# Transposes of normalized and quantized tiles on TensorE instead of DMA, and a rebuilt beginning

### What does this kernel compute?

```python
xn = _layernorm(x)                                   # x: [32768, 1024] over both batches
# recurrent layer
B = xn @ W2 + b2; C = xn @ W3 + b3                   # 16 columns each
delta = softplus(xn @ W1 + b1)
s = xn * delta * sum_n(B * C)
# quantized layer
xh = xn @ H                                          # Hadamard, 1024 x 1024
scale = max(abs(xh), axis=-1) / 7
xq = clip(round(xh / scale), -8, 7) * scale
wq = ternary(weight)                                 # per output row: -1, 0, 1 times mean(abs(row))
g = silu(xq @ wq.T)
out = x + s * g
```

### What was edited?

All tiles are turned on TensorE with the identity in Hs: the normalized tile into psO, the quantized tile (now straight from xqm) into psH; ScalarE copies both out, and the shift by 160 goes into the copy of the quantized tile. The beginning has another order on every engine, row 0 of w1 and w23 comes by broadcasting DMA, and the weight scales are computed on GpSimd.

```diff
 @block.sync
-            for t in range(4, C0 + XL):
-                sp.wait_ge(sWF[min(KC - 1, t + 1)], 16)
+            sp.wait_ge(sWF[5], 16)
+            load(4)
+            sp.wait_ge(sWF[6], 16)
+            load(5)
+            load(6)
+            sp.wait_ge(sWF[7], 16)
+            for t in range(7, C0 + XL):
                 load(t)
-            def turn_xn(t):
...
-                sp.dma_start(out=T3(xnT[t % NXT]), in_=T3(xn[t % NXN]), transpose=True).then_inc(sXNT[t % NXT], 16)
...
-                    sp.dma_start(out=T3(xqT[t % NQT]), in_=T3(xqb[t % 2]),
-                                 transpose=True).then_inc(sXQT[t % NQT], 16)
...
 @block.tensor
             def xh(t):
                 pe.wait_ge(vW, t + 1)
-                if t >= 1:
+
+                if t > TQ:
+                    pe.wait_ge(aQT, t)
+                elif t >= 1:
                     pe.wait_ge(aRD, t)
...
-            def turn_q(t, b):
-                pe.wait_ge(aSH, t + 1)
+            def turn_q(t, ps):
+                pe.wait_ge(aRD, t + 1)
                 for ic in range(KC):
                     sl = slice(ic * 128, (ic + 1) * 128)
-                    last = pe.matmul(psO[b][:, sl], xqb[t % 2][:, sl], Hs[:, 128:256], start=True, stop=True)
+                    last = pe.matmul(ps[:, sl], xqm[t % 2][:, sl], Hs[:, 128:256], start=True, stop=True)
                 last.then_inc(pQ, 1)
...
             for c in range(C0, nt + LAG):
                 if C0 < c < LT - 1:
+                    if c + 3 < nt:
+
+                        if c == 2:
+                            pe.wait_ge(aXT, TX + 1)
+                        if c >= 3:
+                            pe.wait_ge(vP, c - 2)
+                        turn_x(c + 3, (c - 1) % 2)
                     z1(c, 0)
                     z1(c, 1)
                 o3(c - LAG, 0)
+                if c + 1 < nt:
+                    turn_q(c + 1, psH)
...
                 o3(c - LAG, 1)
+                if c == C0:
+                    turn_x(TX, 1)
                 if c + F < nt:
                     xh(c + F)
...
 @block.scalar
-                ac.activation(xqT[t % NQT][:], psO[b][:], AF.Copy).then_inc(aQT, 1)
...
+                ac.activation(xqT[t % NQT][:], ps[:], AF.Copy, scale=-1.0, bias=160.0).then_inc(aQT, 1)
...
-            def shift(t):
...
             for c in range(C0, nt + LAG):
                 if LT - 1 <= c < nt:
+                    if c + 1 < nt:
+                        evac_q(c + 1, psH)
                     gate(c - LAG)
                 if c < nt:
                     exp_z(c)
-                if c + F - 1 < nt:
-                    round_q(c + F - 1)
+                if c == C0:
+                    round_q(TQ)
                 if c < nt:
                     softplus(c)
-                if c + F - 1 < nt:
-                    shift(c + F - 1)
+                if c < LT - 1:
+                    evac_q(c + 1, psH)
                 if c + F + 3 < nt:
                     log_var(c + F + 3)
                 if c < LT - 1:
                     gate_exp(c - LAG)
                 if c + F + 3 < nt:
                     inv_std(c + F + 3)
+                if c == C0:
+                    evac_x(TX, 1)
+                if c + 4 < nt:
+                    evac_x(c + 4, c % 2)
                 if c < LT - 1:
                     gate_log(c - LAG)
+                if c + F < nt:
+                    round_q(c + F)
                 if c < LT - 1:
                     gate_out(c - LAG)
...
 @block.gpsimd
+            load_xs(2)
+            g.dma_start(out=w1r[:], in_=w1_hbm[0:1, :].broadcast_to([128, DM])).then_inc(sR1, 16)
+            load_w1(0)
...
+            scales(0, 2)
             dot_scale(0)
```

More of the change, by code:

```diff
@@ L35 @@
 TQ = 2
+XA = 4
 XS = (2, 3)
@@ L67, in build_nc @@
         b23f = S("b23f", [1, 32], F32)
-        ones = S("ones", [1, 128], BF16)
+        w23r = S("w23r", [128, 32], BF16)
         w1r = S("w1r", [128, DM], BF16)
@@ L100, in build_nc @@
         xqm = [S(f"xqm{i}", [128, DM], BF16) for i in range(2)]
-        xqb = [S(f"xqb{i}", [128, DM], BF16) for i in range(2)]
         xqT = [S(f"xqT{i}", [128, DM], BF16) for i in range(NQT)]
@@ L115, in build_nc @@
         psO = [es.enter_context(nc.psum_tensor(f"psO{i}", [128, DM], F32)) for i in range(2)]
-        sHS = SEM("sHS"); sW23 = SEM("sW23"); sB1 = SEM("sB1"); sB23 = SEM("sB23")
+        sHS = SEM("sHS"); sR1 = SEM("sR1"); sR23 = SEM("sR23"); sW23 = SEM("sW23"); sB1 = SEM("sB1"); sB23 = SEM("sB23")
         sW1 = [SEM(f"sW1_{i}") for i in range(KC)]
@@ L122, in build_nc @@
         sXS = {t: SEM(f"sXS_{t}") for t in XS}
-        sXNT = [SEM(f"sXNT_{i}") for i in range(NXT)]
-        sXQT = [SEM(f"sXQT_{i}") for i in range(NQT)]
         sST = [SEM(f"sST_{i}") for i in range(NP)]
@@ L128, in build_nc @@
         pZ = SEM("pZ"); pO = SEM("pO"); pB = SEM("pB"); pH = SEM("pH"); pT = SEM("pT"); pX = SEM("pX"); pQ = SEM("pQ")
[L129 to L134, removed]
+        aXN = SEM("aXN"); aLV = SEM("aLV"); aRS = SEM("aRS"); aEZ = SEM("aEZ"); aLZ = SEM("aLZ");
+        aRD = SEM("aRD"); aEO = SEM("aEO"); aLO = SEM("aLO"); aSG = SEM("aSG"); aAB = SEM("aAB"); aTE = SEM("aTE"); aXT = SEM("aXT"); aQT = SEM("aQT")
+        vK = SEM("vK"); vSR1 = SEM("vSR1"); vSR23 = SEM("vSR23"); vCW = SEM("vCW"); vDOT = SEM("vDOT"); vU = SEM("vU"); vV = SEM("vV"); vW = SEM("vW"); vP = SEM("vP")
         vQ = SEM("vQ"); vQS = SEM("vQS"); vMX = SEM("vMX"); vNS = SEM("vNS"); vNI = SEM("vNI")
         vST = SEM("vST"); vMV = SEM("vMV"); vNM = SEM("vNM"); vD = SEM("vD")
-        vSW = SEM("vSW"); vTG = SEM("vTG")
-        gD = SEM("gD"); gON = SEM("gON"); gNM = SEM("gNM"); gNC = SEM("gNC"); gXN = SEM("gXN"); gB1 = SEM("gB1"); gB23 = SEM("gB23")
+        vTG = SEM("vTG")
+        gD = SEM("gD"); gSW = SEM("gSW"); gON = SEM("gON"); gNM = SEM("gNM"); gNC = SEM("gNC"); gXN = SEM("gXN"); gB1 = SEM("gB1"); gB23 = SEM("gB23")
         W23s3 = W23s[:].rearrange("p (c n) -> p c n", c=KC)
@@ L152, in wait_xnt @@
         def wait_xnt(eng, t):
[L154 to L164, removed]
+            eng.wait_ge(aXT, t + 1)
         block = es.enter_context(nc.Block())
@@ L181, in _ @@
             sp.dma_start(out=b1f[:], in_=b1_hbm[:]).then_inc(sB1, 16)
-            for t in range(4, C0 + XL):
-                sp.wait_ge(sWF[min(KC - 1, t + 1)], 16)
-                load(t)
-            def turn_xn(t):
-                sp.wait_ge(gXN, t - TX + 1)
-                if t >= NXT:
-                    sp.wait_ge(pZ, t - NXT + 1)
-                sp.dma_start(out=T3(xnT[t % NXT]), in_=T3(xn[t % NXN]), transpose=True).then_inc(sXNT[t % NXT], 16)
[L191 to L197, removed]
-                    sp.dma_start(out=T3(xqT[t % NQT]), in_=T3(xqb[t % 2]),
-                                 transpose=True).then_inc(sXQT[t % NQT], 16)
+            sp.wait_ge(sWF[5], 16)
[5 more added lines that the diff above has]
+            for t in range(7, C0 + XL):
+                load(t)
+            for c in range(C0, D_TAIL + 1 + LAG):
                 if c + XL < nt:
                     load(c + XL)
-                if c + F + 2 < nt:
-                    turn_xn(c + F + 2)
                 t = c - 1 - LAG
@@ L219, in _, with z1_first @@
         def _(pe):
[L220 to L227, removed]
+            def z1_first(k):
+                if k == 0:
+                    wait_xnt(pe, 0)
+                    pe.wait_ge(vDOT, 1)
+                    pe.wait_ge(gB1, 1)
+                pe.wait_ge(vSR1, 2 * k + 2)
+                for ic in (2 * k, 2 * k + 1):
                     for h in range(2):
@@ L230, in z1_first @@
                                          W1c[ic][:, h * 512:(h + 1) * 512], start=(ic == 0), stop=(ic == KC - 1))
-                last.then_inc(pZ, 1)
+                if k == KC // 2 - 1:
+                    last.then_inc(pZ, 1)
             def z1(t, h):
@@ L235, in z1 @@
                     wait_xnt(pe, t)
+                    pe.wait_ge(aEZ, t)
                 else:
@@ L248, in o3 @@
                         pe.wait_ge(aTE, KC)
-                        pe.wait_ge(aXT, TX)
-                    wait_xqt(pe, t)
+                    pe.wait_ge(aXT, min(nt, t + TX + (t > 0)))
+                    pe.wait_ge(aQT, max(TQ, t + 1))
                     if t >= 2:
@@ L288, in turn_x @@
             def turn_x(t, b):
-                pe.wait_ge(aXN, t + 1)
+                if t < XA:
+                    pe.wait_ge(aXN, t + 1)
+                else:
+                    pe.wait_ge(gXN, t - XA + 1)
                 for ic in range(KC):
@@ L293, in turn_x @@
                 last.then_inc(pX, 1)
-            def turn_q(t, b):
-                pe.wait_ge(aSH, t + 1)
+            def turn_q(t, ps):
+                pe.wait_ge(aRD, t + 1)
                 for ic in range(KC):
                     sl = slice(ic * 128, (ic + 1) * 128)
-                    last = pe.matmul(psO[b][:, sl], xqb[t % 2][:, sl], Hs[:, 128:256], start=True, stop=True)
```

(224 more changed lines are left out.)

### What does the profiler show before the change?

One profiled execution on the slowest core, in us unless ns is written; L12 is line 12 of the kernel. 1 busy time (PEld: TensorE's weight loads), 2 busy tenths in 40 slices (PEclk: granted clock), 3 DMA queues, 4 the chain that ended last, 5 costly groups with the idle time before them and its releaser, 6 DMA issues.

```text
span 295.0 us, 6525 instructions; the slowest of 8 cores (293.5 to 295.0 us)
## 1 busy us (share of the span) xinstructions
PE 261.7 (89%) x1715; PEld 136.8 (46%) x1715; DVE 262.7 (89%) x629; ACT 267.5 (91%) x327; POOL 147.6 (50%) x175
## 2 busy tenths in 40 slices
PE   0246758999999999999999999999999999999990
PEld 0135637444455444455444555444455544555430
DVE  1688988999999999999999999999999998886655
ACT  1689697799999999999999999999999999999993
POOL 8620001355555555655555555666666666533330
PEclk9999997999999999999999999999999999999996
DMA  6999985178989999899988987979899555553053
GB/s 148 275 251 216 260 244 193 37 146 213 217 161 267 179 222 246 159 232 168 244 202 191 224 203 212 215 169 234 197 223 231 139 133 134 136 173 99 23 179 142
DMA packets 73239, 55.60 MB, mean 189 GB/s; under 512 B 62579, under 2 KB 62835, under 8 KB 73204
## 3 DMA queue, kind: packets, MB, share of 16 engines
q1 hardware_dynamic: 70468, 47.79, 68.5%
q0 software_dynamic: 2736, 7.41, 10.2%
HBM read 25.37 MB, written 16.78 MB: 143 GB/s over the span
## 4 chain that ended last, share of the span: by engine, by line
PE 78%; DMA 7%; ACT 5%; DVE 3%; issue 3%; POOL 2%; DVEq 0%; ACTq 0%; POOLq 0%
PE psO L254 35%; PE psZ L239 34%; DMA W1c<-w 7%; PE psH L277 5%; PE psZ L267 2%; PE psZ L229 1%; ACT eo L433 1%; POOL W1c L771 1%; ACT lo L437 1%; POOL p L774 1%; ACT ez L423 1%; ACT sg L443 1%; DVE tlt L680 1%; ACT xqb L419 1%; PE psO L284 1%
## 5 line engine op out<-in xcount | busy, mean ns | idle before, releaser
L254 PE MATMUL psO<-ternT,xqT 128*128 128x512 bf16 x512 | 120.5, 379 | 0.6 <-DMA xqT<-xqb 0.6
L239 PE MATMUL psZ<-W1c,xnT 128*128 128x512 bf16 x496 | 112.1, 379 | 0.0
L846 POOL TENSOR_TENSOR p<-xb,p 128x1024 f32<-128x1024 f32 x30 | 70.7, 2357 | 12.9 <-DVE p L635 12.7
L254 PEld LDWEIGHTS psO<-ternT,xqT 128*128 128x128 bf16 x512 | 47.6, 97 | 54.0 <-issue 1.0
L239 PEld LDWEIGHTS psZ<-W1c,xnT 128*128 128x128 f16 x496 | 47.3, 98 | 51.7
L818 POOL TENSOR_SCALAR xn<-xb,rs,nm 128x1024 f16<-128x1024 f32 x28 | 33.5, 1195 | 54.8 <-DVE wq L581 54.7
L547 DVE BATCH_NORM_STATS2 st<-xb 128x6 f32<-128x512 f32 x64 | 40.8, 679 | 5.3 <-DMA xb<-x 5.3
L591 DVE TENSOR_REDUCE mx<-psH 128x1 f32<-128x1024 f32 x32 | 39.2, 1224 | 4.1 <-PE psH L277 4.1
L635 DVE SCALAR_TENSOR_TENSOR p<-psO,ncc,qd 128x1024 f32<-128x1024 f32 x31 | 39.6, 1279 | 0.7 <-DVE qd L628 0.7
L410 ACT ACTIVATE xqm<-psH,c,ninv 128x1024 bf16<-128x1024 f32 x32 | 38.3, 1198 | 0.0
L443 ACT ACTIVATE sg<-lo 128x1024 f16<-128x1024 f32 x31 | 32.8, 1057 | 5.0 <-ACT lo L437 0.8
(11 more groups left out here) (83 smaller groups left out, 289.1 us busy)
## 6 DMA issues: line engine op xcount, KB each, us to landing
out<-p SPq DMA_DIRECT2D x31, 512.0 KB, 4.6
xb<-x SPq DMA_DIRECT2D x30, 512.0 KB, 4.8
W1c<-w POOLq DMA_DIRECT2D x8, 256.0 KB, 20.0
p<-wf POOLq DMA_DIRECT2D x4, 512.0 KB, 14.4
xb<-x POOLq DMA_DIRECT2D x2, 512.0 KB, 10.7
wfx<-wf POOLq DMA_DIRECT2D x2, 512.0 KB, 27.2
eo<-wf POOLq DMA_DIRECT2D x1, 512.0 KB, 20.0
lo<-wf POOLq DMA_DIRECT2D x1, 512.0 KB, 26.1
```

The costliest lines, as they stand in the source:

```text
L239: last = pe.matmul(psZ[:, h * 512:(h + 1) * 512], xnT[t % NXT][:, ic * 128:(ic + 1) * 128], W1c[ic][:, h * 512:(h + 1) * 512], start=(ic = ...
L254: last = pe.matmul(o[:, h * 512:(h + 1) * 512], xqT[t % NQT][:, ic * 128:(ic + 1) * 128], ternT[:, ic * DM + h * 512:ic * DM + (h + 1) * 512],
L846: g.tensor_tensor(p[t % NP][:], xb[t % NX][:], p[t % NP][:], ALU.subtract).then_inc(gD, 1)
```

### How long did it take before?

| | us |
|---|---|
| time, median of 3 runs (lowest, highest) | 297.15 (296.51, 297.27) |
| the profiled execution's own time | 296.53 |
| span of its slowest core | 295.0 (cores: 293.5 to 295.0) |
| TensorE matmul busy | 261.7 (89%) |
| VectorE busy | 262.7 (89%) |
| ScalarE busy | 267.5 (91%) |
| GpSimd busy | 147.6 (50%) |
| DMA queue of SyncE and ScalarE issues, share of 16 engines | 68.5% |
| DMA queue of GpSimd issues, share of 16 engines | 10.2% |

### Did it help?

The edit cost 13.1% of the run time.

The changed kernel takes 335.75 us (median of 4 runs, 335.4 to 337.26) against 297.11 us before: the ratio is 1.1315 with a 95% interval of 1.1277 to 1.1352. It is slower by 38.6 us. Some executions run in a slower state, with a lower granted clock on the cores of a die; the times in this document are medians of the executions outside it.

What follows compares the result with a forecast made beforehand. TensorE was taken to bound the loop, rising from 7.56 to 8.46 us a tile with ScalarE close at 8.34. 297.15 us + 28 for transposes and waits - 5 from the beginning = 320 us, between 312 and 327.

Steps and rivals of the forecast that it cites:

- TensorE bounds the old loop without a gap: Old loop: one turn is TensorE work without a gap, 7.56 us a tile; TensorE busy 80.00 of 80 us.
- a transpose of a tile costs it 0.45 us: Loop, TensorE: each transpose is eight 128-column matmuls, 0.45 us; two a tile make 7.56 + 0.90 = 8.46 us.
- ScalarE would have 8.34 us a tile: Loop, ScalarE: shift replaced by a copy, plus one more copy of 0.92 us: 7.42 + 0.92 = 8.34 us.
- the new waits would be worth 0.1 us a tile: Loop: o3 waiting for the psO copy, xh for the psH copy, and ScalarE's changed order; 3 us in all.
- the loop and the end would cost 28 us: 27 turns by 0.90 us, 24 us; three later transposes of quantized tiles, 1 us; waits, 3 us.
- the beginning would give 5 us back: Rebuilt beginning: TensorE busy only 6.34 of 10 us from 40 to 50 us, so 5 us regained.
- the beginning would have to start the loop 25 us earlier for a gain: Strongest opposite case: loop begins near 25 instead of 50.40 us and its waits vanish, giving 296.65 us; faster 0.02.

### Why was the prediction wrong?

It had the direction and the price of the new work right, and missed its range (312 to 327 us) by the beginning first and by what stands beside TensorE second.

- That TensorE bounds the old loop without a gap, and that a transpose of a tile costs it 0.45 us: right. With the Hadamard product done three times over in the old kernel, that is, the same columns added and nothing else, the time rose from 297.33 to 322.68 us, 25.35 us for 29 tiles; the forecast had 0.90 us a tile, 25 us in all.
- That ScalarE would have 8.34 us a tile: close. Near the end of the new loop, where the rounding waits for nothing, ScalarE takes 8.40 us from one rounding to the next. The Trainium skill, "Perfetto Trace Analysis", section "Identifying the Most-Contended Engine", takes the occupancy of ScalarE as a fair measure of how near it is to its limit. By that measure it was near in the new loop, 95% (76.27 us of 80), but its limit was not what held the turn: with the copies cut to 128 of 1024 columns it read 78% (62.52 us of 80), and the time stayed at 335.55 us.
- That the new waits would be worth 0.1 us a tile: 0.20 measured (8.66 us a turn against 8.46). TensorE does stand where the forecast looked, in front of xh, which starts 0.15 us after the copy out of psH has ended. But it is not the copy that sets the turn. What closes at 8.66 us is a circle that the new order on ScalarE made: the rounding of a later tile was put ahead of the gate, the gate product on VectorE waits for the gate, and the next row maximum, on which the next rounding depends, stands behind that product in VectorE's queue. With the copies cut to 128 of 1024 columns and the transposes to one matmul in eight the time stayed at 334.69 us; with the gate also put back ahead of the rounding it fell to 315.83 us. Putting the gate ahead without the cuts gained nothing (337.79 us), because that order makes another circle longer, from 8.40 to 8.65 us a turn: between ScalarE and TensorE, through the exp that frees psZ, the second half of o3 and the gate.
- That the loop and the end would cost 28 us: 29.1 us in the loop and 3.3 us at the end, 32.4 us. The loop is over by these waits, and the end by 2.3 us, where the forecast had 1 us. At the end the quantized tiles are still rounded, turned and copied in a row, and TensorE waits 1.63 us for a rounding.
- That the beginning would give 5 us back: this step failed outright, and it is the larger part of the miss, 11.8 us. Up to z1 of tile 2, the first product with W1 inside the loop, the new kernel is 6.84 us later. The forecast read a gap on TensorE (6.34 us busy of 10) as room, without following what the gap waited for. The new beginning in front of the old loop took 301.78 us against 297.33, and the old beginning in front of the new loop 333.62 us against 335.75; so 2.1 to 4.6 us are its own (4.6 by the start of z1 of tile 2), and the rest is the longer first turn, with three transposes ahead of that z1 and a wait of 1.57 us for a copy. Inside the beginning nothing was isolated; the trace shows VectorE standing 4.06 us before the first subtraction of row 0 of w1, which now comes ahead of the butterfly of tile 0, ScalarE busy 8.58 us of the 15 from 15 to 30 us where it was 13.65, the last weight block turned at 52.44 us instead of 49.35, and the first o3 at the lower clock level, 1.64 us longer.
- That the beginning would have to start the loop 25 us earlier for a gain: right as a condition, and far from met.

The main cause of the measured 38.6 us is the loop, 29.1 of the 39.2 us in the spans: 7.55 us a turn became 8.63. TensorE's transposes alone account for 0.87 to 0.90 us of that, and the circle through VectorE and ScalarE for the rest. But the transposes are not what one could take away to get it back: cut to one matmul in eight they left the time at 335.39 us, because the circle holds 8.66 us without them. The DMA transposes which the change removed had ended no wait in the old loop's turns, where TensorE was busy 80.00 us of 80.

### What carries over to other kernels?

Work taken off a queue that ended no wait gained nothing here, and put on the engine that filled the turn it cost its full length. When several engines are nearly full, a chain of waits names one of them, and a cut of that one alone can move nothing: add up each engine's starts over a turn, look for circles through in-order queues, and cut all of them at once to see whether they are the whole list. An order that opens one circle can lengthen another, and a wait too short for the list of waits can be the one that closes it: look at the distance from the end of what an operation reads to its start. A gap at the beginning is room only if what ends it comes earlier too.

### What did the runs show of the hardware?

Dependent neighbours on ScalarE cost about 0.25 us more from start to start than independent ones (1.16 to 1.21 us against 0.90 to 0.97 at 1024 columns, in the run with the gate ahead of the rounding and one matmul for each transpose). For a single operation with a constant scale and bias the Trainium skill, "ScalarE: Activation LUTs", section "What ACT_TABLE_LOAD costs", gives 186 ns plus 0.833 ns a column. By that an estimate for 1024 columns is 1.04 us, and the rows agree (1.00 to 1.06 us). It also says that neighbours overlap by about 93 ns; the independent ones here agree, and those that read their neighbour's result do not.

A small GpSimd operation in the beginning took longer while VectorE was busy with a weight block. On GpSimd, the kernel after:

```profile
38.29 1.43 POOL L760 TENSOR_SCALAR swh<-absum 128x2 f32<-128x2 f32 x1 [3.20 <-ACT sg L440]
39.78 0.22 POOL L761 TENSOR_SCALAR sw<-absum 128x2 f32<-128x2 f32 x1
```

The same form took 1.43 and 0.22 us; VectorE's comparison of a weight block with its threshold (tlt) ran from 38.23 and a subtraction of row 0 of w1 to 39.64. The other way round, a butterfly step of VectorE took 1.27 instead of 0.42 us at 16.45, with a GpSimd cast running from 16.41 to 17.44. The Trainium skill, "Perfetto Trace Analysis", section "Optimizing Scalar/DVE Operations", says that the two engines share an SBUF read port; the traces agree with that, though no run here separated it.
